# Attention numerators of two examples in one pass every second step, with a pipeline one step longer

## The edit

Numerators of two examples are made together in every second step: 12 blocks, four high, fill three column ranges of 128 partitions, where 6 blocks filled one and a half. The steps that follow (column sums, `nT`, transposes back, reciprocal, multiply) run once for the pair, on 3 ranges and 24 denominators. The division falls into the step after the numerators, and the projection one step later (`ATT_SKEW` 12 to 13). The two halves of a context block are written 16 columns apart and not 15. Query tiles go from 4 to 6, context tiles from 2 to 4, while `nT`, `csum` and `rden` become single tiles. The context product waits for `cbd` in each step. The loop body holds 8 steps. To find the memory, the feed-forward tiles `q0` and `k2` lie elsewhere, and GpSimd clears them later, in the steps where both blocks run.

```diff
-ATT_SKEW, FFN_SKEW = 12, 16
+ATT_SKEW, FFN_SKEW = 13, 16
 def joined(eng, att, mix, both, before=None):
-    head, start = -(-(ATT_SKEW + 1) // 4), BATCH - EARLY
-    for t in range(4 * head):
-        att(t, t % 4, t // 4)
-    with eng.Fori(head, start // 4) as i:
-        for j in range(4):
-            att(i * 4 + j, j, i)
+    head, start = -(-(ATT_SKEW + 1) // 8), BATCH - EARLY
+    for t in range(8 * head):
+        att(t, t % 8, t // 8)
+    with eng.Fori(head, start // 8) as i:
+        for j in range(8):
+            att(i * 8 + j, j, i)
...
+    PAIR = 2 * HH
+    def qf(k):
+        return qf_odd[k % 4 // 2] if k % 2 else qf_even[k % 8 // 2]
+    def pairs(i, j, skew):
+        return 2 * i + (j - skew) // 2
+    def numerators():
+        return B_R[0:S, 0:PAIR * RP].rearrange("p (n w r) -> p n w r", n=PAIR, w=2)[:, :, :, 0:R1]
... TensorE, transposes back
-            if there(b, BATCH):
-                pe.wait_ge(a["nT"], b + 1)
-                for n in range(2):
-                    last = nc.tensor.transpose(B_R[0:S, NB + n * 128:NB + (n + 1) * 128], nT[(j - BK) % 2][:, n, :], ident[:, :])
+            if (j - BK) % 2 and there(b, BATCH):
+                pe.wait_ge(a["nT"], pairs(i, j, BK) + 1)
+                for n in range(3):
+                    last = nc.tensor.transpose(B_R[0:S, n * 128:(n + 1) * 128], nT[:, n, :], ident[:, :])
                 last.then_inc(p["back"], 1)
... TensorE, context
-                if due(b) and (isinstance(b, int) or (j - CT) % 4 in (1, 2)):
+                if due(b):
                     pe.wait_ge(d["cbd"], b)
... TensorE, numerators
-            if there(b, BATCH):
-                if isinstance(b, int):
-                    pe.wait_ge(d["cbd"], b + 1)
-                if due(b):
-                    pe.wait_ge(d["rn"], b)
-                for n in range(HH):
-                    c, q = RP * (n % 4), n // 4
-                    last = nc.tensor.matmul(B_R[c:c + RP, q * SP:(q + 1) * SP], cbd[(j - NU) % 2][:, n, :],
-                                            qf[(j - NU) % 4][:, n, :], start=True, stop=True)
+            if (j - NU) % 2 and there(b, BATCH):
+                c = pairs(i, j, NU)
+                pe.wait_ge(d["cbd"], b + 1)
+                if due(b - 1):
+                    pe.wait_ge(d["rn"], c)
+                for n in range(PAIR):
+                    u, q, c = k - NU - 1 + n // HH, n // 4, RP * (n % 4)
+                    last = nc.tensor.matmul(B_R[c:c + RP, q * SP:(q + 1) * SP], cbd[u % 4][:, n % HH, :],
+                                            qf(u)[:, n % HH, :], start=True, stop=True)
                 last.then_inc(p["num"], 1)
... ScalarE
-            if there(b, BATCH):
-                act.wait_ge(p["num"], b + 1)
...
-                for n in range(2):
-                    last = nc.scalar.activation(nT[(j - BK) % 2][:, n, :], B_R[:, n * SP:n * SP + S], ACT.Identity,
-                                                bias=csum[(j - BK) % 2][:, n:n + 1])
+            if (j - BK) % 2 and there(b, BATCH):
+                act.wait_ge(p["num"], pairs(i, j, BK) + 1)
+                nc.scalar.activation(csum[:, :], B_R[:, 0:3 * SP].rearrange("p (n s) -> p n s", n=3)[:, :, S], ACT.Copy)\
+                    .then_inc(a["csum"], 1)
+                act.wait_ge(a["csum"], pairs(i, j, BK) + 1)
+                for n in range(3):
+                    last = nc.scalar.activation(nT[:, n, :], B_R[:, n * SP:n * SP + S], ACT.Identity, bias=csum[:, n:n + 1])
                 last.then_inc(a["nT"], 1)
... VectorE
-            if there(b, BATCH):
...
-                nc.vector.reciprocal(rden[u][:, :].rearrange("p (n w) -> p n w", w=2), num[:, :, :, NY]).then_inc(d["rden"], 1)
+            if (j - BK) % 2 and there(b, BATCH):
+                dve.wait_ge(p["back"], pairs(i, j, BK) + 1)
+                nc.vector.reciprocal(rden[:, :].rearrange("p (n w) -> p n w", w=2), numerators()[:, :, :, NY]).then_inc(d["rden"], 1)
...
-                    last = nc.vector.reduce_sum(cbd[(j - CT) % 2][rows, :, w * R1:(w + 1) * R1],
+                    last = nc.vector.reduce_sum(cbd[(j - CT) % 4][rows, :, w * RP // 2:w * RP // 2 + R1],
                                                 B_C[rows, 0:HH * 3 * R1].rearrange("p (n w r) -> p n r w", n=HH, w=3), AX)
...
```

More of the change, by code:

```diff
@@ L217, in both @@
                 def both(b, t):
-                    att0(b, b % 4, b // 4)
+                    att0(b, b % 8, b // 8)
                     mix0(t, t % 16, t // 16)
-                    att1(b, b % 4, b // 4)
+                    att1(b, b % 8, b // 8)
                     mix1(t, t % 16, t // 16)
@@ L238, in opening_piece @@
                 def opening_piece(b):
-                    att0(b, b % 4, b // 4)
+                    att0(b, b % 8, b // 8)
                 def both(b, t):
-                    att1(b, b % 4, b // 4)
-                    att0(b + 1, (b + 1) % 4, (b + 1) // 4)
+                    att1(b, b % 8, b // 8)
+                    att0(b + 1, (b + 1) % 8, (b + 1) // 8)
                     mix0(t, t % 16, t // 16)
@@ L277, in att_step @@
                         clear(t % 2, (None, 0)[t // 10])
-                    if isinstance(t, int) and 12 <= t < 16:
-                        clear(t % 2, t // 2 - 5)
+                    if isinstance(t, int) and 12 <= t < 14:
+                        clear(t % 2, 1)
                 def mix_step(t, j, i):
@@ L314, in joined @@
 def joined(eng, att, mix, both, before=None):
-    head, start = -(-(ATT_SKEW + 1) // 4), BATCH - EARLY
-    for t in range(4 * head):
-        att(t, t % 4, t // 4)
-    with eng.Fori(head, start // 4) as i:
-        for j in range(4):
-            att(i * 4 + j, j, i)
-    for t in range(start // 4 * 4, start):
-        att(t, t % 4, t // 4)
+    head, start = -(-(ATT_SKEW + 1) // 8), BATCH - EARLY
[4 more added lines that the diff above has]
+            att(i * 8 + j, j, i)
+    for t in range(start // 8 * 8, start):
+        att(t, t % 8, t // 8)
     ramp = -(-FFN_SKEW // 16)
@@ L784, in attention @@
     WIDE = 5
+    kf = [sb(f"kf{i}", [S, HEADS * M]) for i in range(2)]
+    kh = [sb(f"kh{i}", [SP, HEADS * M], f16) for i in range(2)]
+    kl = [sb(f"kl{i}", [SP, HEADS * M], f16) for i in range(2)]
     mx_all = sb("mx_all", [S, BATCH, HEADS])
@@ L795, in attention @@
     zT = [sb(f"zT{i}", [KZ, 2, S], bf16) for i in range(2)]
[L796 to L804, removed]
+    qf_even = [sb(f"qf_even{i}", [128, HH, SP]) for i in range(4)]
+    qf_odd = [sb(f"qf_odd{i}", [128, HH, SP]) for i in range(2)]
+    cbd = [sb(f"cbd{i}", [128, HH, RP]) for i in range(4)]
+    nT = sb("nT", [128, 3, S])
+    csum = sb("csum", [128, 3])
+    rden = sb("rden", [S, 2 * HEADS])
+    rn = [sb(f"rn{i}", [S, 2 * HEADS * NY]) for i in range(2)]
     rnT = [sb(f"rnT{i}", [HH * NY, 2, S]) for i in range(2)]
@@ L864, in expand_q, with step @@
             last.then_inc(p["eq"], 1)
-        def step(t, j, i):
+        def step(t, k, i):
+            j, i = k % 4, 2 * i + k // 4
             if there(t - KQ, BATCH):
@@ L902, in step @@
                     pe.wait_ge(ysum_in, 16)
-                    pe.wait_ge(g["zero"], 11)
+                    pe.wait_ge(g["zero"], 15)
                 for n in range(HH):
@@ L920, in step @@
             if there(b, BATCH):
-                if isinstance(b, int):
-                    pe.wait_ge(d["rn"], b + 1)
+                if (j - PJ) % 2 == 0:
+                    pe.wait_ge(d["rn"], pairs(i, j, PJ) + 1)
                 pe.wait_ge(a["z"], t - Z + 1 if there(t - Z, BATCH) else BATCH)
@@ L925, in step @@
                     last = nc.tensor.transpose(B_T[0:HH * NY, (2 + n) * S:(3 + n) * S],
-                                               rn[(j - PJ) % 2][:, n * HH * NY:(n + 1) * HH * NY], ident[0:S, 0:S])
+                                               rn[(j - PJ) % 4 // 2][:, (2 * ((j - PJ) % 2) + n) * HH * NY:]
+                                               [:, 0:HH * NY], ident[0:S, 0:S])
                 last.then_inc(p["rnT"], 1)
@@ L950, in step, with step1 @@
                 dash(t, 3)
-        def step1(t, j, i):
+        def step1(t, k, i):
+            j, i = k % 4, 2 * i + k // 4
             b = t - PJ
@@ L971, in keys @@
             if opening(b) and half == 0:
-                act.wait_ge(g["zero"], 11)
+                act.wait_ge(g["zero"], 15)
                 act.wait_ge(g["sum"], 8)
@@ L979, in queries, with step @@
             act.wait_ge(p["eq"], 2 * b + 1 + half)
-            nc.scalar.activation(qf[u % 4][:, 3 * half:3 * half + 3, 0:S],
+            nc.scalar.activation(qf(u)[:, 3 * half:3 * half + 3, 0:S],
                                  B_X[half][:, 0:3 * S].rearrange("p (n s) -> p n s", n=3), ACT.Exp,
                                  bias=ln4[:, :]).then_inc(a["eq"], 1)
-        def step(t, j, i):
+        def step(t, k, i):
+            j, i = k % 4, 2 * i + k // 4
             if opening(t):
@@ L990, in step, with step1 @@
             b = t - BK
```

(68 more changed lines are left out.)

## The computation

```python
def attn(x):                                  # x: 64 examples, 125 frames, 192 features; 12 heads of 16
    q, k, v = (split_heads(x @ W) for W in (Wq, Wk, Wv))
    qp = softmax_kernel(q, proj, is_query=True)      # exp features, 64 a head
    kp = softmax_kernel(k, proj, is_query=False)
    d_inv = 1.0 / einsum('bhsm,bhm->bhs', qp, kp.sum(axis=2))
    ctx = einsum('bhsm,bhsd->bhmd', kp, v)
    out = einsum('bhsm,bhmd,bhs->bhsd', qp, ctx, d_inv)
    return merge_heads(out) @ Wo
h = h + attn(layernorm(h))
h = h + ffn(layernorm(h))
```

## Baseline

| what | value |
|---|---|
| median of three runs | 631.93 us |
| the profiled execution's own time | 631.95 us |
| span of its profile | 630.0 us |
| busy: TensorE / VectorE / ScalarE / GpSimd | 94% / 85% / 80% / 51% |
| granted TensorE clock, 80 to 120 us / 120 to 400 us | 0.68 / 1.00 |
| numerator matmuls of one step, on the chain of waits | 0.62 us |
| transposes back of one step, on the chain of waits | 0.22 us |
| two `nT` activations of one step, on the timeline | 0.62 us |
| waits of the numerators for `rn`, 130 to 350 us | 7.4 us in 34, and 1.4 us in 3 |

### One profiled run, no edit

How to read it: one execution, slowest core, us unless ns; L and a number is a source line. 1 busy time by engine, 2 the same in 40 slices (tenths; PEclk the granted TensorE clock), 3 DMA queues, 4 the chain that set the end, 5 groups by cost and what they waited for, 6 DMA issues and landing times.

```text
span 630.0 us, 18690 instructions
## 1 busy us (share of the span) xinstructions
PE 592.2 (94%) x5453; PEld 480.0 (76%) x5453; DVE 536.7 (85%) x1746; ACT 503.8 (80%) x1549; POOL 323.5 (51%) x553
## 2 busy tenths in 40 slices
PE   5898688999999999999999889999999999999986
PEld 2554335788888888888877768999999999999874
DVE  1689878999999999999988788888888888888663
ACT  3899736999999999999998568777777777787763
POOL 2336765987777777777778143333333333333220
PEclk9999756999999999999999999999999999999999
DMA  4530000000000000000000000000000000000011
GB/s 121 121 81 14 5 2 1 3 3 0 0 0 0 0 0 0 0 0 0 0 2 3 1 2 19 24 23 26 24 24 24 24 24 23 21 23 26 26 32 37
DMA packets 20015, 11.95 MB, mean 19 GB/s; under 512 B 10335, under 2 KB 19684, under 8 KB 19976
## 3 DMA queue, kind: packets, MB, share of 16 engines
q1 hardware_dynamic: 19418, 11.33, 6.6%
q10 hardware_dynamic: 558, 0.14, 0.1%
HBM read 5.21 MB, written 6.14 MB: 18 GB/s over the span
## 4 chain that ended last, share of the span: by engine, by line
PE 72%; DVE 10%; issue 2%; ACT 2%; DVEq 0%
PE bank L1358 8%; PE bank L847 7%; PE bank L959 7%; PE bank L1303 6%; PE bank L946 6%; PE bank L1331 6%; PE bank L1344 3%; PE bank L1374 3%; PE bank L855 3%; PE bank L1375 3%; PE bank L1318 3%; PE bank L862 2%; PE bank L1286 2%; PE bank L885 2%; PE bank L906 2%
## 5 line engine op out<-in xcount | busy, mean ns | idle before, releaser
L1163 POOL TENSOR_TENSOR kl<-kf,kh 125x768 f16<-125x768 f32 x64 | 105.1, 1642 | 9.4 <-POOL kh L1157 1.1
L975 ACT ACTIVATE kf<-bank,ln 125x384 f32<-125x384 f32 x128 | 74.4, 582 | 10.5 <-PE bank L855 5.5
L980 ACT ACTIVATE qf<-bank,ln 128x375 f32<-128x375 f32 x128 | 73.5, 574 | 1.8 <-PE bank L862 0.5
L1157 POOL CAST kh<-kf 125x768 f16<-125x768 f32 x64 | 52.6, 822 | 39.7 <-ACT kf L975 39.6
L1421 ACT ACTIVATE f_prob<-bank,f_nmax 125x125 f32<-125x125 f32 x192 | 67.3, 362 | 6.6 <-DVE f_nmax L1499 6.2
L1627 POOL TENSOR_TENSOR f_rstd<-f_vare,neg_half 125x1 f32<-125x1 f32 x64 | 36.7, 574 | 66.8 <-DVE f_vare L1503 66.6
L1033 DVE TENSOR_REDUCE mx_all<-bank 125x384 f32 (+1 forms) x128 | 67.3, 531 | 0.1
L1033 DVE TENSOR_REDUCE mxk<-bank 125x6 f32<-125x384 f32 x128 | 65.4, 552 | 2.2 <-PE bank L847 0.8
L1070 DVE TENSOR_REDUCE cbd<-bank 64x90 f32<-64x270 f32 x128 | 55.3, 432 | 0.9
L959 PE MATMUL bank<-w_vo,rnT 84*125 84x192 f32 x256 | 52.6, 328 | 1.2 <-ACT rnT L1021 1.2
L1467 DVE TENSOR_TENSOR h_all<-bank,h_all 125x192 f32 (+1 forms) x64 | 22.7, 355 | 32.3 <-PE bank L1375 31.4
(11 more groups left out here) (238 smaller groups left out, 2127.9 us busy)
## 6 DMA issues: line engine op xcount, KB each, us to landing
out<-h_all SPq DMA_DIRECT2D x64, 93.8 KB
xg<-in_x SPq DMA_DIRECT2D x16, 195.3 KB
f_w<-in_f_w SPq DMA_DIRECT2D x1, 304.0 KB
f_w<-in_f_w SPq DMA_DIRECT2D x2, 152.0 KB
wqk_a<-in_wq SPq DMA_DIRECT2D x1, 144.0 KB
wqk_a<-in_wk SPq DMA_DIRECT2D x1, 144.0 KB
wv_a<-in_wv SPq DMA_DIRECT2D x1, 144.0 KB
projb<-in_projb SPq DMA_DIRECT2D x1, 144.0 KB
```

Of the source, the lines that this page charges most:

```text
L975: nc.scalar.activation(kf[u % 2][:, half * HALF:(half + 1) * HALF], B_X[half][0:S, 0:HALF], ACT.Exp, bias=ln4[0:S, :]).then_inc(a["ek"], 1)
L980: nc.scalar.activation(qf[u % 4][:, 3 * half:3 * half + 3, 0:S], B_X[half][:, 0:3 * S].rearrange("p (n s) -> p n s", n=3), ACT.Exp, bias=l ...
L1163: nc.gpsimd.tensor_tensor(kl[(j - KQ) % 2][0:S, :], kf[(j - KQ) % 2][:, :], kh[(j - KQ) % 2][0:S, :], ALU.subtract).then_inc(g["kl"], 1)
```

## Measured

Run time went up by 0.72%.

The kernel became slower: 637.63 us (7 runs, 635.04 to 639.81) against 632.69 us (7 runs, the three from above among them), a ratio of 1.0072 with a 95% interval of 1.0048 to 1.0096. The profiled execution took 635.78 us, with a span of 634.0 us.

What follows compares the result with a forecast made beforehand. The prediction took VectorE to bound the attention stage. Saving 0.18 us a pair over 26 pairs gave 4.7 us, with little from head and overlap and perhaps 0.5 us lost to lag: 627.8 us, range 622.5 to 634.

Steps and rivals of the forecast that it cites:

- VectorE sets the pace of the attention stage: Attention stage: VectorE, busy for 39.51 of 40 us, is the limit, and TensorE waits for its division in most steps.
- that slack: Attention stage: TensorE drops one transpose in four (0.11 us a pair) and a wait, ScalarE some work; no time by itself.
- The gain in the attention stage, 4.7 us: Attention at full pace, about 120 to 322 us: joint divisions save VectorE 0.18 us a pair over 26 pairs, 4.7 us.
- The overlap with the feed-forward block adds little: Where attention overlaps the feed-forward block, and in the head, the change was to add little; no size given.
- one more step of lag: Attention's projection comes one step later, which was to cost perhaps 0.5 us.
- The strongest slower case named, uneven steps: Attention: twelve numerators hold TensorE 1.24 us every odd step, VectorE idles 0.3 us a pair; 636 us; slower overall 0.20.

## Review

### Why the prediction was wrong

The prediction was that the kernel becomes faster, 627.8 us. It took 637.63 us against 632.69 us before.

**What was left out: where the code lies.** The main cause of the loss is that VectorE stalls at the two back jumps of the feed-forward loop, which the change doesn't touch. The prediction counted the work of the engines and put the longer program, with its attention loop body of 8 steps and not 4, at nothing. This body and the steps around it put 65 more VectorE instructions ahead of the feed-forward loop. By an estimate from the place of the stalls and from packets of 8 KB, the 316 instructions of that loop then reach across four blocks of 128 and not three, with a border right behind the jump's target. At each jump VectorE waits 1.2 to 1.4 us for the target's block and 2.2 to 2.4 us for the next. The steps over the jumps went from 4.74 us each to 7.35 and 7.12 us, 4.99 us in all. The rest of the attention and the feed-forward block was faster by 1.97 us together. Another 0.99 us of the 4.0 us by which the profile's span grew lies in front of the first attention step, in code that the change leaves alone, where the traces of this case differ by up to 1.2 us.

Runs with empty VectorE instructions near the kernel's start show the cause. The kernel after the change with 16 of them took 630.19 us, 0.9957 of the kernel before. The kernel before the change with 65 of them took 638.11 us, 1.0093. The kernel after with 128 of them, a whole block, took 636.92 us and kept both stalls. So neither the pairing nor the moved tiles are needed for the loss, and added instructions don't cure it as such: where in a block the loop lies decides. The length alone isn't to blame either: the kernel before with nothing but the body of 8 steps, 82 instructions more ahead of the loop, took 632.30 us and has no stall.

The Trainium skill ("Runtime: NRT & Kernel Launch", Instruction fetch mechanics) has the rule that a taken branch out of the window forces a fetch, and the traces agree: 9 instruction packets between 440 and 520 us in the slow kernel, none in the kernel before.

The medians with and without the 16 instructions differ by 7.4 us, more than the two jumps cost in the profiled execution. One addition was seen: in the kernel before with 65 empty instructions the granted TensorE clock fell to half (1.2 GHz) behind the first stall, in which TensorE had stood idle, and the next step took 5.11 us where 3.63 us are usual. Whether that happens in the other long executions (the slow kernel's runs reach from 635.04 to 639.81 us) no trace shows. The kernel before spreads too, from 631.36 to 635.36 us in 18 runs, and that is open as well.

**VectorE sets the pace of the attention stage: right.** It stays busy for 39.49 of 40 us after the change, while TensorE's busy time falls from 39.66 to 38.61 us and ScalarE's from 37.63 to 35.06 us, and that slack bought nothing there.

**The gain in the attention stage, 4.7 us: mis-sized, hardly any of it came.** Over 23 whole pairs of steps with attention alone the time went from 179.00 to 178.93 us. The sum said that two divisions cost 0.74 us and one joint division 0.56 us, 0.18 us saved a pair. Measured, two steps went from 7.64 to 7.59 us, 0.05 us a pair, and where the second of them is the longer fourth step from 7.95 to 7.93 us.

Both terms were off. A step without a division takes 3.50 us where a step took 3.82 us, so that a division had cost 0.32 us and two of them 0.64 us, not 0.74. The prediction had read the cost from distances between starts, and part of such a distance wasn't the division's: two reductions of scores in a row start 0.93 us before what follows, where with the reciprocal between them the two took 0.47 + 0.41 = 0.88 us. And the joint division costs 7.59 - 2 x 3.50 = 0.59 us, not 0.56. The multiply came out as estimated (0.42 us for 0.41), the reciprocal didn't: 24 values cost 0.21 us from start to start where 0.15 was estimated, and its mean went from 225 to 297 ns, 6 ns a value.

Of the little that was saved, 0.7 us went again at the attention loop's five back edges in this stretch, 0.11 to 0.18 us each. The same longer body without the pairing shows no such excess, so it comes with the two together; its cause is open.

**"The overlap with the feed-forward block adds little", and one more step of lag costs perhaps 0.5 us: wrong, in the kernel's favour.** From the last attention step to the first output of the feed-forward block the time fell from 63.57 to 62.04 us, and it is 62.04 us too in the kernel with the 16 empty instructions. This is most of what the change gains without the stalls, 2.5 us by the medians (630.19 against 632.72 us), where 4.1 us were forecast. TensorE's fewer transposes (0.11 us a pair) and the wait for the division of the same step that it no longer has could pay in this stretch, where both blocks are under way, but no run took them apart.

**The strongest slower case named, uneven steps: it didn't occur.** Twelve numerators in a row were to make VectorE idle 0.3 us a pair. No wait of VectorE is listed between 130 and 320 us, and the same pairing with the feed-forward loop out of its bad place is faster than the kernel before. The forecast time of that case, 636 us, is near the measured one by chance.

### What to carry to other kernels

When a change makes a program longer, look at every loop behind it: a loop whose instructions reached across three blocks without a fetch fetched them again at each pass when they reached across four. The trace shows this as idle time ended by "issue" at the first instructions of the body and as instruction packets in a loop that had none. Before judging such a change, run it with a few empty instructions ahead of the loop; here 16 of them were the difference between 0.7% slower and 0.4% faster. And when small instructions are merged, price a reciprocal by its values too, and take the saving from a whole step with and without it rather than from distances between starts.

### What the runs showed of the hardware

- VectorE's program was brought in packets of 8 KB, and its stalls go with blocks of 128 instructions: adding 16 instructions cured them (630.19 us), and adding 128 left them (636.92 us). A loop of 316 instructions over three blocks had no packets between 440 and 520 us in the kernel before and one in the kernel after with 16 empty instructions; over four blocks there were 7 to 9 (7 in the kernel before with 65 empty instructions).
- A fetch at a jump held VectorE up for 1.2 to 1.4 us, and a second right behind it for 2.2 to 2.4 us. The first alone cost next to nothing here: with 32 empty instructions added to the kernel before, one stall of 1.3 us at each jump lay for the most part inside a wait that was there anyway, and the time was 633.22 us against 633.42 us.
- A stall of one engine cost twice in one case: TensorE, idle behind VectorE (busy 0.28 of 2 us), got clock 0.50 for the next 2 us, and a step took 1.5 us more. It happened at one of the six jumps traced in the three slow kernels.
- A reciprocal of 125 partitions took 225 ns for 12 values and 297 ns for 24.
